# Route tables, routed experts and combine in one block, with early weight and row loads

## What was changed

The three stages no longer have a block each. Their functions allocate their tiles and semaphores at the top level and return one function per engine; one block then runs tables, experts and combine one after the other on every engine. Where the border of a block kept the order, semaphores do: `s_tab` counts the four tables, and the first steps of the combine wait for the counters of the experts stage (`E`), or for the scatters (`y_st`). The sync engine has nothing to wait for before its first weight loads. In the combine it issues the row loads of the first four chunks (and the gate's) as soon as its expert loads are done, and waits for the last scatters only before it loads the accumulators. What is not shown below moved unchanged, apart from its indentation; VectorE's and ScalarE's first combine steps got waits of the same kind as TensorE's.

```diff
@@ program
-        experts(nc, top, sem, tile, bank, half, locals(), route_tables, ff)
-        combine(nc, top, sem, tile, bank, half, locals(), ff)
+        routed = experts(nc, top, sem, tile, bank, half, locals(), route_tables, ff)
+        shared = combine(nc, top, sem, tile, bank, half, locals(), ff, routed)
+        with nc.Block() as block:
+            @block.sync
+            def _(sp):
+                routed["sync"](sp)
+                shared["sync"](sp)
+
+            @block.gpsimd
+            def _(pool):
+                route_tables["gpsimd"](pool)
+                routed["gpsimd"](pool)
+                shared["gpsimd"](pool)
...
@@ tables, on VectorE (tab_end, tab_e, ids_all; four increments in all)
-                nc.vector.tensor_copy(tab_end[:], half(1)[0:1, 0:E])
+        nc.vector.tensor_copy(tab_end[:], half(1)[0:1, 0:E]).then_inc(s_tab, 1)
...
-                nc.vector.tensor_copy(ids_all[:].rearrange("p n t -> p (n t)"), bank[3][:, 0:NCOL * P])
+        nc.vector.tensor_copy(ids_all[:].rearrange("p n t -> p (n t)"), bank[3][:, 0:NCOL * P]).then_inc(s_tab, 1)
@@ experts, on the sync engine
         for e in range(WSLOTS):
             load(e, e)
+        sp.wait_ge(s_tab, 1)
         with sp.Fori(WSLOTS, EXPERTS - WSLOTS, WSLOTS) as e:
@@ experts, on TensorE, ScalarE and VectorE
+        pe.wait_ge(s_tab, 4)
         steps(pe, step)
@@ combine, on the sync engine
-                    if valid(ahead):
+            if valid(ahead) and not (isinstance(ahead, int) and ahead < SLOTS):
                 r = (q + 3) % SLOTS
                 at_least(sp, S["xT_ps"], ahead - SLOTS + 1)
                 sp.dma_start(h2[:, r, :], rows_of(h2_dram, ahead)).then_inc(h2_in[r], 16)
             if isinstance(t, int) and t == -3:
+                for a in range(SLOTS):
+                    sp.dma_start(h2[:, a, :], rows_of(h2_dram, a)).then_inc(h2_in[a], 16)
                 for b in range(BATCH):
                     sp.dma_start(gate[:, b, :], mod_dram[b:b + 1, 5 * DM:6 * DM].broadcast_to([P, DM])).then_inc(gate_in, 16)
             if valid(nxt):
                 r = (q + 2) % SLOTS
                 at_least(sp, S["o_done"], nxt - SLOTS + 1)
                 sp.dma_start(x1[:, r, :], rows_of(x1_dram, nxt)).then_inc(x1_in[r], 16)
+                if isinstance(nxt, int) and nxt == 0:
+                    for i in range(YSLOTS):
+                        sp.wait_ge(y_st[i], 16 * NBLK // YSLOTS)
                 for dst, dram in zip(acc, acc_dram):
                     sp.dma_start(dst[:, r, :], rows_of(dram, nxt)).then_inc(a_in[r], 16)
@@ combine, on TensorE
             if valid(nxt):
                 r = (q + 1) % SLOTS
                 pe.wait_ge(h2_in[r], 16 * (nxt // SLOTS + 1))
+                if isinstance(nxt, int) and nxt < 2:
+                    pe.wait_ge(E["xT_lo"], NBLK)
...
             if valid(t):
                 r = q % 2
                 pe.wait_ge(S["xT_lo"], t + 1)
+                if isinstance(t, int) and t < 2:
+                    pe.wait_ge(E["w_ready"], NSET)
+                    pe.wait_ge(E["h_done"], NBLK)
```

More of the change, by code:

```diff
@@ new lines, in tables @@
+    past = sb("past", [P, NCOL, E - 1])
+    used = sb("used", [P, NCOL, E - 1])
+    e_col = sb("e_col", [P, NCOL])
+    b_col = sb("b_col", [P, NCOL])
+    row = sb("row", [P, NCOL], I32)
+    lst_i = sb("lst_i", [P, NCOL, P], I32)
+    lst = sb("lst", [P, NCOL, P])
+    ends = sb("ends_b", [P, E])
+    s_row = sem("s_row_c")
+    s_lst = sem("s_lst")
+    s_num = sem("s_num")
+    s_tr = sem("s_tr")
+    s_ib = sem("s_ib")
+    s_blk = sem("s_blk")
+    s_cum = sem("s_cum")
+    s_own = sem("s_own")
@@ new lines, in tables, with on_gpsimd @@
+    s_tab = sem("s_tab")
+    def on_gpsimd(pool):
+        nc.gpsimd.iota(nbase0[:], [[-SEG, E]], base=KEY, channel_multiplier=0,
+                       allow_small_or_imprecise_dtypes=True).then_inc(s_ib, 1)
+        nc.gpsimd.iota(iota_b[:], [[1, NBLK]], base=0, channel_multiplier=0,
+                       allow_small_or_imprecise_dtypes=True).then_inc(s_ib, 1)
+        nc.gpsimd.iota(iota_c[:], [[P, NCOL]], base=0, channel_multiplier=1,
+                       allow_small_or_imprecise_dtypes=True).then_inc(s_ib, 1)
+        pool.wait_ge(s_row, 1)
+        for j in range(NCOL):
+            pool.indirect_dma_start(lst_i[:, j, :], None, list_dram.rearrange("(r n) a -> r (n a)", n=P),
+                                    bass.IndirectOffsetOnAxis(ap=row[:, j:j + 1], axis=0)).then_inc(s_lst, 16)
@@ new lines, in on_vector @@
+    def on_vector(dve):
+        own = Order(dve, s_own, 0)
+        own.begin(0)
+        tt, ts = nc.vector.tensor_tensor, nc.vector.tensor_scalar
+        dve.wait_ge(s_ib, 1)
+        own.mark(tt(cnt[:], nbase0[:], nbase[:], ALU.subtract))
+        own.wait()
+        own.mark(ts(cnt_i[:], cnt[:], float(P - 1), None, ALU.add))
+        own.wait()
+        own.mark(nc.vector.tensor_single_scalar(blk_i[:], cnt_i[:], P.bit_length() - 1, ALU.arith_shift_right))
+        own.wait()
+        own.mark(ts(blk[:], blk_i[:], 1.0, None, ALU.max))
+        own.wait()
+        own.mark(tt(blk_d[0:E, :], blk[0:E, :], ident[0:E, 0:E], ALU.mult))
+        own.wait()
+        nc.vector.tensor_reduce(blk_col[0:E, :], blk_d[0:E, :], AX.X, ALU.add).then_inc(s_blk, 1)
+        dve.wait_ge(s_cum, 1)
+        own.mark(nc.vector.tensor_copy(end_col[0:E, :], half(0)[0:E, 0:1]))
+        own.wait()
+        dve.wait_ge(s_ib, 2)
+        ts(ge[0:E - 1, :], iota_b[0:E - 1, :], end_col[0:E - 1, :], None, ALU.is_ge).then_inc(s_blk, 1)
+        nc.vector.tensor_copy(tab_end[:], half(1)[0:1, 0:E]).then_inc(s_tab, 1)
+        own.mark(nc.vector.tensor_copy(ends[:], half(1)[:, 0:E]))
+        own.wait()
+        dve.wait_ge(s_ib, 3)
+        own.mark(tt(past[:], iota_c[:].unsqueeze(2).to_broadcast([P, NCOL, E - 1]),
+                    ends[:, 0:E - 1].unsqueeze(1).to_broadcast([P, NCOL, E - 1]), ALU.is_ge))
+        own.wait()
+        own.mark(nc.vector.tensor_reduce(e_col[:], past[:], AX.X, ALU.add))
+        own.mark(tt(used[:], past[:], blk[:, 0:E - 1].unsqueeze(1).to_broadcast([P, NCOL, E - 1]), ALU.mult))
+        own.wait()
+        own.mark(nc.vector.tensor_reduce(b_col[:], used[:], AX.X, ALU.add))
+        own.wait()
+        own.mark(tt(b_col[:], iota_c[:], b_col[:], ALU.subtract))
+        own.wait()
+        own.mark(nc.vector.scalar_tensor_tensor(out=b_col[:], in0=e_col[:], scalar=float(SEG // P),
+                                                in1=b_col[:], op0=ALU.mult, op1=ALU.add))
+        own.wait()
+        ts(row[:], b_col[:], float(PADS // P), None, ALU.min).then_inc(s_row, 1)
+        dve.wait_ge(s_cum, 2)
+        for j in range(2):
+            nc.vector.tensor_copy(tab_e[:, j * HB:(j + 1) * HB], half(4 + j)[0:1, 0:HB]).then_inc(s_tab, 1)
+        dve.wait_ge(s_lst, 16 * NCOL)
+        nc.vector.tensor_copy(lst[:], lst_i[:]).then_inc(s_num, 1)
+        dve.wait_ge(s_tr, 1)
+        nc.vector.tensor_copy(ids_all[:].rearrange("p n t -> p (n t)"), bank[3][:, 0:NCOL * P]).then_inc(s_tab, 1)
@@ new lines, in on_tensor @@
+    def on_tensor(pe):
+        pe.wait_ge(s_blk, 1)
+        bc = blk_col[0:E, 0:1].to_broadcast([E, P])
+        nc.tensor.matmul(half(0)[0:E, 0:1], tri[0:E, 0:E], blk_col[0:E, :], start=True, stop=True)
+        nc.tensor.matmul(half(1)[:, 0:E], bc, tri[0:E, 0:E], start=True, stop=True).then_inc(s_cum, 1)
+        pe.wait_ge(s_blk, 2)
+        for j in range(2):
+            cols = slice(j * HB, (j + 1) * HB)
+            last = nc.tensor.matmul(half(4 + j)[:, 0:HB], ones[0:E - 1, :], ge[0:E - 1, cols], start=True, stop=True)
+        last.then_inc(s_cum, 1)
+        pe.wait_ge(s_num, 1)
+        for j in range(NCOL):
+            last = nc.tensor.transpose(bank[3][:, j * P:(j + 1) * P], lst[:, j, :], ident[:])
+        last.then_inc(s_tr, 1)
@@ L1216, in split_products @@
+    return dict(tab_e=tab_e, ids_all=ids_all, tab_end=tab_end, s_tab=s_tab, gpsimd=on_gpsimd, tensor=on_tensor, vector=on_vector)
 def split_products(nc, acc, lhs, rhs, n):
@@ L1448, in combine, with sb @@
-def combine(nc, top, sem, tile, bank, half, env, ff):
+    def sb(name, shape, dt=FP32):
+        return tile(top, name, shape, dt)
+    ids = sb("ids", [P, SLOTS], I32)
+    xg = sb("xg_e", [P, SLOTS, ROW])
+    xg_flat = xg[:].rearrange("p s n -> p (s n)")
+    y = sb("y_e", [P, YSLOTS, DM])
+    w_in = [sem(f"w_in{i}") for i in range(WSLOTS)]
+    g_in = [sem(f"g_in{i}") for i in range(SLOTS)]
+    y_st = [sem(f"y_st{i}") for i in range(YSLOTS)]
+    names = "w_ready id_done xT_ps xT_hi xT_lo gu_ps gu_th silu h_done hT_ps hT_hi hT_lo y_ps y_sb".split()
@@ new lines, in experts, with piece, entry, steps @@
+    S = {n: sem("e_" + n) for n in names}
+    PIECES = 2
+    def piece(i):
+        return slice(i * (WPE // PIECES), (i + 1) * (WPE // PIECES))
+    def entry(t, i):
+        return t[0:1, i:i + 1] if isinstance(i, int) else t[0:1, bass.ds(i, 1)]
+    def steps(eng, step, first=-1):
```

(234 more changed lines are left out.)

451 lines of the change are left out of this document (118 added, 333 removed).

## What the kernel has to compute

```python
# x: (4, 2048, 512) -> 8192 tokens of D = 512; F = 256, E = 64 experts, TOPK = 8
topk_w, topk_idx = _route(x, w_router, b_router)
idx_flat = topk_idx.reshape(-1)
sort = jnp.argsort(idx_flat); tok = sort // TOPK
x_sorted = x_flat[tok]
group_sizes = jnp.bincount(idx_flat, length=e)
g = jax.lax.ragged_dot(x_sorted, we_gate, group_sizes)
u = jax.lax.ragged_dot(x_sorted, we_up, group_sizes)
o = jax.lax.ragged_dot(jax.nn.silu(g) * u, we_down, group_sizes)
y = jnp.zeros_like(x_flat).at[tok].add(o * w_sorted[:, None])
shared = silu(x @ ws_gate) * (x @ ws_up) @ ws_down
x = x + gb * (y + shared)
```

## Where the time went without the edit

| quantity | value |
|---|---|
| median of 3 runs | 5862.05 us (5860.84 to 5863.24) |
| span of the profiled execution | 5864.0 us |
| TensorE (PE) busy | 5615.8 us, 96% |
| TensorE weight loads (PEld) busy | 4290.0 us, 73% |
| VectorE (DVE) busy | 3599.8 us, 61% |
| ScalarE (ACT) busy | 2627.0 us, 45% |
| GpSimd (POOL) busy | 3537.8 us, 60% |
| TensorE busy in 5500-5527 us, 5527-5555 us, 5555-5600 us | 25.44, 7.00, 44.92 us |
| granted TensorE clock in the same stretches | 1.00, 0.57, 1.00 |

### One profiled run, no edit

The page is one execution under the profiler, slowest core; times in us unless marked ns, Lnnn a source line. Parts: engine busy times, 40 slices in busy tenths (PEclk is TensorE's granted clock), DMA queues, the critical chain, the costliest instruction groups (busy, mean ns, idle before and its releaser), DMA issues. The chain is left out here.

```text
span 5864.0 us, 109800 instructions
## 1 busy us (share of the span) xinstructions
PE 5615.8 (96%) x28797; PEld 4290.0 (73%) x28798; DVE 3599.8 (61%) x10033; ACT 2627.0 (45%) x5588; POOL 3537.8 (60%) x2980
## 2 busy tenths in 40 slices
PE   5999999999999999994999999999999999999899
PEld 3666666666666666663888888887888888888687
DVE  4989888889889888883444444443444444444355
ACT  3555555555555555551333333333333333333322
POOL 2667767667667667663555555555555555555487
PEclk8999999999999999996999999999999999999999
DMA  5444443444434434433788878778777778877687
GB/s 209 155 149 145 165 158 143 161 148 149 169 144 155 153 143 162 149 142 137 148 215 222 196 187 224 180 160 237 154 171 197 160 161 223 212 194 180 130 274 254
DMA packets 340192, 1028.38 MB, mean 175 GB/s; under 512 B 57108, under 2 KB 61460, under 8 KB 339172
## 3 DMA queue, kind: packets, MB, share of 16 engines
q1 hardware_dynamic: 194232, 703.53, 32.8%
q0 software_dynamic: 145568, 321.56, 28.2%
q10 hardware_dynamic: 144, 0.29, 0.0%
HBM read 580.45 MB, written 444.74 MB: 175 GB/s over the span
## 5 line engine op out<-in xcount | busy, mean ns | idle before, releaser
L1339 POOL DMA_INDIRECT acc_dram<-y_e,ids x576 | 910.7, 1581 | 1111.3 <-ACT y_e L1412 687.4
L1220 PE MATMUL bank<-w_hi,x_hi 128*128 (+1 forms) x2560 | 1057.0, 413 | 0.0
L1220 PE MATMUL bank<-w_hi,x_lo 128*128 (+1 forms) x2560 | 1002.1, 391 | 0.0
L1220 PE MATMUL bank<-w_lo,x_hi 128*128 (+1 forms) x2560 | 1001.4, 391 | 0.0
L1430 DVE TENSOR_TENSOR h_lo<-bank,h_hi 128x256 fp32r<-128x256 f32 x576 | 243.7, 423 | 756.9 <-ACT h_hi L1401 756.4
L1412 ACT ACTIVATE y_e<-bank,xg_e 128x512 f32<-128x512 f32 x576 | 396.4, 688 | 691.9 <-PE bank L1220 691.9
L617 POOL DMA_INDIRECT list_dram<-tok_id,pos x512 | 595.5, 1163 | 155.9 <-issue 154.7
L1331 POOL DMA_INDIRECT xg_e<-h_dram,ids x576 | 571.2, 992 | 195.3 <-issue 174.5
L1406 ACT ACTIVATE th_f<-bank 128x256 f32<-128x256 f32 x576 | 221.3, 384 | 1015.8 <-PE bank L1220 1015.8
L783 PEld LDWEIGHTS bank<-xn_t,w_in 128*128 128x128 f32 x5120 | 587.5, 190 | 67.1 <-ACT btok L659 65.5
L783 PE MATMUL bank<-xn_t,w_in 128*128 128x131 f32 x5120 | 605.1, 276 | 14.9 <-ACT btok L659 14.2
(11 more groups left out here) (247 smaller groups left out, 10453.7 us busy)
## 6 DMA issues: line engine op xcount, KB each, us to landing
hi_dram<-w_hi_m SPq DMA_DIRECT2D x130, 768.0 KB, 3.3
lo_dram<-w_raw SPq DMA_DIRECT2D x130, 768.0 KB, 4.8
w_hi<-hi_dram SPq DMA_DIRECT2D x130, 768.0 KB, 7.5
w_lo<-lo_dram SPq DMA_DIRECT2D x130, 768.0 KB, 10.3
w_raw<-in_w_experts_dram SPq DMA_DIRECT2D x128, 768.0 KB, 5.0
acc_dram<-zeros SPq DMA_DIRECT2D x130, 256.0 KB, 2.8
acc_c<-acc_dram SPq DMA_DIRECT2D x128, 256.0 KB, 3.5
h_dram<-h SPq DMA_DIRECT2D x64, 288.0 KB, 4.0
```

The lines of the kernel that those rows point to most:

```text
L1220: last = nc.tensor.matmul(acc, a, b, start=(i == 0), stop=(i == len(terms) - 1))
L1339: pool.indirect_dma_start(acc_dram[r % NACC], bass.IndirectOffsetOnAxis(ap=ids[:, r:r + 1], axis=0), y[:, r % YSLOTS, :], None, compute_op ...
```

## Measured

The edit hardly moved the run time (-0.34%).

The changed kernel takes 5842.6 us (5842.1 to 5848.4, 6 runs) against 5862.7 us before (5860.8 to 5865.5, 6 runs): ratio 0.9966, 95% interval 0.9954 to 0.9977. The prediction was 5835 us.

The account below looks back on a forecast made before the run. TensorE was taken to bound the kernel on both sides of the two removed block borders, so idle time removed there comes off the end; gains of 6.4 and 20.6 us, together 27, gave 5862 - 27 = 5835 us, between 5828 and 5846.

Parts of the forecast that it names:

- the border between the tables and the experts: Tables to first expert product: weights issued some 17 us earlier, gather at its usual speed; gain about 6.4 us.
- the second border: Last expert product to steady combine: token rows already in place, 21.6 us sooner, less 1 us for the accumulator; gain 20.6 us.
- The microsecond of stall: First combine chunks: row loads of chunk 4 queue behind the accumulator and may hold TensorE; 1 us taken.
- The step that failed: Tables to experts: early weights landed before the ids exist, gather needs 4.3 us, rows there at about 2751.2 us.
- the forecast 24.7: First expert product, counted from the start of the tables at 2728.9 us: products forecast to start near 2753.6 us.
- The feared reversal: Both borders: sync queue waiting for the last scatter starves TensorE, early weights slow list gathers; 5866 us, slower given 0.02.

## Review

### Why the prediction was nearly right, and which step failed

Forecast were 5835 us, 27 us less than before: 6.4 at the border between the tables and the experts, 20.6 at the border between the experts and the combine. Measured were 5842.6 us, 20 us less. The direction was right and the time fell into the stated range, but one of the two terms was almost absent, and a cost at the end was not seen. What kept the time in the range is the size of the other term.

**The main cause of the gain is the second border, and it was sized right.** From the last expert product to the steady combine (the seventh chunk) the changed kernel needs 20.5 us less than the kernel before in one profile and 21.8 in another; 20.6 were forecast. Two things make it up. The block end with its meeting of all engines is gone, which had cost the landing of the scatters and another 5.6 us of GpSimd's drain before any combine load could start. In the kernel before, the first load of rows and TensorE's first combine work stand so:

```profile
5539.19 0.33 SPq L1496 DMA_DIRECT2D h_c<-h_dram  x1
...
5541.81 1.12 PE L1547 MATMUL bank<-ident,h_c 128*128 128x128 f32 x4 [14.98 <-DMA h_c<-h_dram]
```

And the rows of the first chunks lie in SBUF long before they are needed (they are issued at 5335.9, nearly 200 us ahead), so TensorE waits 1.2 us at most at this point instead of 15.0 and keeps its full clock: 1.00 in 5527 to 5555 us, where it had been granted 0.57. With the rows loaded only after the last scatters, in the same joined block, the kernel took 5853.4 us against 5844.3 us for the change on the same chip: 9 us of the gain are the early rows, and the other 12 (5865.3 - 5853.4, by its interval 5 to 16) are the whole difference that is left without them. At this border the trace of the kernel with the late rows shows 9.7 us less than before; the rest is the sum of what was gained and lost elsewhere, the longer end (below) among it. The microsecond of stall that was forecast for the rows of the fifth chunk was there in one profile of the changed kernel, 0.99 us, and absent in the other.

**The step that failed: that the weights, issued some 17 us earlier, would have landed before the token ids exist, so that the token gather would need only its usual 4.3 us.** The size of the transfer was not in the sum. Three experts are twelve loads of 768 KB, 9.4 MB, and in the kernel before the same loads had already kept the DMA engines full, at 385 to 439 GB/s once they had started. DMA of the changed kernel from 2728 to 2770 us, in 40 equal slices, with the median us to landing of each kind:

```profile
GB/s 0 0 88 275 392 445 416 427 410 421 433 404 425 390 390 384 414 398 433 410 404 433 398 427 415 404 410 378 202 0 16 0 127 154 0 0 0 0 233 48
...
q1 hardware_dynamic: 1728, 9.44, 56.7%
...
w_hi<-hi_dram SPq DMA_DIRECT2D x6, 768.0 KB, 7.2
w_lo<-lo_dram SPq DMA_DIRECT2D x6, 768.0 KB, 8.5
xg_e<-h_dram,ids POOLq DMA_INDIRECT x6, 4.5
lst_i<-list_dram,row POOLq DMA_INDIRECT x5, 6.1
```

The same gathers before the change, over the same stretch, where the weight loads came after the lists and beside the token gathers:

```profile
xg_e<-h_dram,ids POOLq DMA_INDIRECT x6, 7.9
lst_i<-list_dram,row POOLq DMA_INDIRECT x5, 2.5
```

At about 410 GB/s, 9.4 MB take 23 us, when only 17 lay between the start of the loads and the point by which they were to have landed. With the gathers' own 2 MB the stretch of full DMA ran from 2730 to nearly 2758 us. It lay over the gathers of the token lists, which landed in 6.1 us instead of 2.5, and over the first token gathers. The tables had run beside nearly idle DMA queues before; now their gathers had to share: the lists were complete 3.4 us later, and the first product came 30.0 us after the start of the tables instead of 31.1. The 5.3 us by which it missed the forecast 24.7 are 3.1 for the token gather, issued later, 1.7 for its rows, used 6.0 us after the issue instead of 4.3, 0.3 for the work between them and the product, and 0.2 in the forecast's own addition (2747.08 + 4.3 is 2751.4 and not 2751.2). The weights of the first expert had indeed landed by 2739.8; it was the two sets behind them that took the gain, and they had time: the slot of expert 0 is free for its next weights only at 2841.9 us. The Trainium skill, DMA: Bandwidth & Descriptors, section "Queues, rings and completion order", says that each DMA engine goes round its queue rows a packet at a time; by that rule a small gather behind a full queue is slowed but not held until the queue is empty. The trace agrees: the list gathers, issued from 2736.2 to 2741.2, landed in 6.1 us each, while the loads kept the DMA engines full until nearly 2758. The Trainium skill puts the fabric's ceiling at 435 GB/s (DMA: Bandwidth & Descriptors, section "Specifications"). The full slices here lie at 378 to 445, one of them above that figure, and there the measurement decides.

What shows it is one edit: with only the first expert's weights loaded ahead and the other two after the first token gathers, the lists landed in 2.5 us again, the first product came 24.2 us after the start of the tables, and the kernel took 5835.6 us. The forecast of 24.7 us (2753.6 - 2728.9) had been right for a kernel that keeps the path's own gathers clear of bulk loads. With the weights loaded only after the tables the kernel took 5841.6 us, against 5844.3 us for the change on the same chip: as the change has them, the early loads are worth nothing that can be measured.

**What was not in the sum: a debt that moved to the end.** GpSimd's drain after its long run of indirect DMAs took 5.6 us at the end of the experts block before. The forecast counted it as part of the vanishing border. It did not vanish: the drain now stands at the end of the only block, lasts 6.9 us, and ends 3.4 us after the last store has been seen. With a drain put right after the last scatter, where it runs beside the landing of the scatters, the last one fell to 1.4 us and the kernel ended 2.5 us after its last sum instead of 5.9; its time was 5841.4 us, 22.5 us under the kernel before, where the change is 20.0 and 21.1 us under it; that difference is within the spread of the runs.

**The feared reversal** (the sync queue, blocked on the scatters, starves TensorE, and slow lists eat both gains, 5866 us) came true in its second half only: the lists were slowed by 3.6 us, but the first chunks lost 1 us in one profile and nothing in the other.

**What stays open.** From the first expert product to the last, the stage took 2766.5 us before, 2767.5 and 2769.8 us in two profiles of the changed kernel, 2765.6 with one expert's weights loaded ahead, 2765.4 with all weights after the tables, 2766.0 with the rows after the scatters and 2771.1 with the added drain. The tables started at 2728.9 us before, and between 2724.4 and 2729.6 in the six profiles of kernels with the joined block, though the work ahead of them is the same. These differences are as large as the effects at the first border. Of the 8.7 us by which the kernel with one expert's weights ahead beat the change on the same chip, 5.7 lie at the border and the rest in the experts stage; no run tells whether that is chance.

### What to carry to other kernels

Before a transfer is moved ahead, divide its bytes by the rate that the profile shows for a full queue, and look at what the path itself gathers in that time: load ahead what the next step needs and let the rest wait until the path's own small transfers have landed. When two blocks are joined, list what their border did besides waiting (a drain, a reset, a clock that fell) and find where each of these goes; a drain is best put where its engine has to wait anyway. And an early load can pay twice where it closes the last gap of the bounding engine: here the clock stayed up as well (1.00 instead of 0.57).

### What the runs showed of the hardware

- A drain of GpSimd after a long run of indirect DMAs lasts about 5.6 us beyond the last thing it has to wait for: 5.6 us at the end of the experts block before (1152 indirect DMAs, 576 gathers and 576 scatters, all landed), 5.3 us at the end of the mixer, 5.6 of 6.9 us at the end of the changed kernel, 300 us after the last of them. At the end of the combine block before, after 320 us of elementwise work and no indirect DMA, it lasted as long as GpSimd's last operation, 1.4 us. After five indirect DMAs, at the end of the old tables block, it ended 1.7 us after the last issue (2741.5 to 2743.2). Once paid it was not asked again: after the added drain, the last one took 1.4 us.
- The same small gather of a token list landed in 2.5 us beside nearly idle queues and in 6.1 us beside loads that kept all DMA engines full.
- After the idle time of the first border TensorE ran its first 7 to 12 products at the lower of its two clock levels, 1.2 GHz (0.63 us each against 0.39; granted clock 0.50 from 2760 to 2763 us in the kernel before), in each of these kernels. After the second border of the changed kernel, with a gap of 1.2 us, it ran none so (granted clock 1.00 from 5527 to 5530 us). With a gap of 9.2 us there it ran twelve, at a granted clock of 0.50.
